# Layer-1 steps that normalise x block by block and cast their own weights, in an 8-core transformer kernel

**Trace summary.** One profiled execution on the slowest core, in us unless ns is written; L12 is line 12 of the kernel. 1 busy time (PEld: TensorE's weight loads), 2 busy tenths in 40 slices (PEclk: granted clock), 3 DMA queues, 4 the chain that ended last, 5 costly groups with the idle time before them and its releaser, 6 DMA issues.

```text
span 3744.2 us, 47312 instructions; the slowest of 8 cores (3693.2 to 3744.2 us)
## 1 busy us (share of the span) xinstructions
PE 3152.1 (84%) x15447; PEld 1415.8 (38%) x15754; DVE 1542.5 (41%) x2300; ACT 1522.3 (41%) x2149; POOL 562.9 (15%) x590
## 2 busy tenths in 40 slices
PE   0025798979797979898999999999999997999996
PEld 0012343434343434343444444343434343444443
DVE  1054434343334333434343534344343433125556
ACT  1054343434343434344434344434353443136556
POOL 1002303020212121212130303031211210000000
PEclk9976899989899999999999999999999999999998
DMA  9965436363535464533333333333424244312222
GB/s 142 116 151 163 113 107 147 112 148 123 132 131 129 138 131 140 135 136 112 133 127 110 127 132 107 134 107 119 140 97 143 100 138 157 131 68 100 91 91 96
DMA packets 105677, 463.56 MB, mean 124 GB/s; under 512 B 11424, under 2 KB 19744, under 8 KB 96032
## 3 DMA queue, kind: packets, MB, share of 16 engines
q1 hardware_dynamic: 102912, 410.77, 32.5%
q0 software_dynamic: 2528, 49.75, 10.6%
HBM read 484.59 MB, written 72.35 MB: 149 GB/s over the span
## 4 chain that ended last, share of the span: by engine, by line
PE 67%; DMA 9%; DVE 8%; ACT 6%; issue 6%; another core or an unknown queue 3%; SPq 1%; DVEq 0%; ACTq 0%
PE ps L576 30%; PE ps L595 8%; PE ps L657 7%; PE ps L761 6%; DMA w1sl<-w1s 5%; PE ps L640 4%; DMA p1x<-x 3%; PE ps L670 3%; DVE efd L1085 3%; PE ps L764 2%; PE ps L621 2%; DVE o_asm L1066 1%; ACT pT L859 1%; PE ps L681 1%
## 5 line engine op out<-in xcount | busy, mean ns | idle before, releaser
L576 PE MATMUL ps<-h2n,w1sl 128*128 128x512 bf16 x5517 | 1275.4, 384 | 152.7 <-DMA w1sl<-w1s 92.1
L576 PEld LDWEIGHTS ps<-h2n,w1sl 128*128 128x128 bf16 x5632 | 549.8, 99 | 807.2 <-issue 193.0
L657 PE MATMUL ps<-ffn,w2sl 128*128 128x512 bf16 x2730 | 657.6, 381 | 16.6 <-DMA w2sl<-w2s 8.2
L1002 DVE SCALAR_TENSOR_TENSOR ffn<-ps,c_cols,gel 128x512 bf16<-128x512 f32 x352 | 264.2, 750 | 863.9 <-PE ps L576 714.4
L846 ACT ACTIVATE gel<-ps,c_cols 128x512 bf16<-128x512 f32 x352 | 241.9, 687 | 606.6 <-PE ps L576 606.1
L657 PEld LDWEIGHTS ps<-ffn,w2sl 128*128 128x128 bf16 x2816 | 261.6, 98 | 328.1 <-issue 58.8
L859 ACT ACTIVATE pT<-ps,negm 128x1024 bf16<-128x1024 f32 (+3 forms) x312 | 325.3, 1077 | 120.5 <-PE ps L621 120.3
L556 POOL TENSOR_TENSOR efp<-yh,rs 128x512 f32<-128x512 bf16 x48 | 76.4, 1591 | 1628.3 <-DVE nb L1186 1628.3
L540 POOL TENSOR_TENSOR t<-qc,tab 128x512 f32<-128x512 bf16 x128 | 162.8, 1272 | 661.1 <-ACT qc L823 368.6
L691 PE MATMUL ps<-ident,p1xn 128*128 128x128 bf16 x256 | 32.1, 305 | 266.6 <-ACT p1xn L919 263.7
L761 PE MATMUL ps<-xnT,W 128*128 128x512 bf16 x998 | 228.5, 379 | 2.6 <-DVE yh L1074 1.2
(11 more groups left out here) (115 smaller groups left out, 3016.2 us busy)
## 6 DMA issues: line engine op xcount, KB each, us to landing
w1sl<-w1s SPq DMA_DIRECT2D x352, 512.0 KB, 3.6
w2sl<-w2s SPq DMA_DIRECT2D x128, 704.0 KB, 4.3
W<-wqks SPq DMA_DIRECT2D x48, 1024.0 KB, 7.7
w1s<-w POOLq DMA_DIRECT2D x10, 2048.0 KB, 53.2
p1x<-x SPq DMA_DIRECT2D x32, 512.0 KB, 6.2
x<-x SPq DMA_DIRECT2D x32, 512.0 KB, 3.5
out<-x SPq DMA_DIRECT2D x32, 512.0 KB, 2.6
w2s<-w POOLq DMA_DIRECT2D x4, 2816.0 KB, 108.3
```

The source lines that it names most:

```text
L576: mm = pe.matmul(out=PS[:, 2 * (k % 2) + ga, :], lhsT=w1sl[K % 4][:, kc, ga * 128:(ga + 1) * 128], rhs=h2n[:, kc, :], start=(j == 0), stop ...
L657: mm = pe.matmul(out=PS[:, c % 2, :], lhsT=w2sl[C % 2][:, fk, :], rhs=ffn[:, fk, :], start=(fk == 0), stop=(fk == PAIRS - 1))
L1002: dve.scalar_tensor_tensor(out=ffn[:, k, :], in0=PS[:, 2 * (k % 2) + 1, :], scalar=b1_c(s // NW, 1, k), in1=gel[k % 2][:], op0=ALU.add, op ...
```

**Old kernel.**

| what | value |
|---|---|
| median of 3 runs | 3754.98 us (3748.62 to 4045.43) |
| the profiled execution's own time, and its span | 3745.77 us, 3744.2 us |
| spans of the eight cores | 3693.2 to 3744.2 us |
| busy: PE, DVE, ACT, POOL | 84%, 41%, 41%, 15% |
| hardware DMA queue | 410.77 MB, 32.5% of 16 engines' span |
| software (casting) DMA queue | 49.75 MB, 10.6% of 16 engines' span |
| stretch 0 to 290 us | PE busy 27.29 us, DMA share 0.90, 142 GB/s |
| stretch 598.6 to 790.7 us (layer 1) | PE busy 172.23 us, granted clock 0.94 |
| stretch 2050 to 2220 us (layer 2) | PE busy 160.46 us, granted clock 0.99 |

**Computes.**

```python
xn = layernorm(x)                      # no weights; both branches read it
# branch 1: causal banded attention (span 256) on xn, then layernorm: s
# branch 2: two transformer layers on xn: g = silu(...)
for l in range(2):
    h = shift_token(x)                 # half of the features come from the token before
    q, k, v = split(h @ wqkv[l])       # 8 heads of 64; q, k normalised, scaled, rotated
    x = x + local_attention(q, k, v) @ wo[l]     # windows of 512, each sees the one before
    h = layernorm(shift_token(x)) * g[l] + b[l]
    a, g = split(h @ w1[l] + b1[l])    # 1024 -> 2 x 2730
    x = x + (a * gelu(g)) @ w2[l] + b2[l]
out = x_in + s * g
```

**Modification.** The prologue loads, normalises and transposes only block 0 (four tiles). Block m = n + 1 is loaded, normalised and transposed within step n of layer 1, in slots of the 22-pair loop; its transposes use the PSUM bank of the q and k transposes, and some of those move to later slots. The projection weights of layer 1's first step are cast straight into SBUF and, apart from that, cast to DRAM for the steps behind it. The pass s = 0 (the first feed-forward part) casts each w1 and w2 slice from float32 in DRAM into its ring buffer, and SyncE's queue writes it from there to the bfloat16 copy that later steps load. The casts of layer 2's weights and of W_qkv become 48 pieces, eight in each of the steps 2 to 7, issued in given slots of GpSimd's loop.

```diff
-RS_AT = {5: 0, 11: 1}
-MUL_AT = {6: 0, 7: 1, 8: 2, 9: 3, 12: 4, 13: 5, 14: 6, 15: 7}
-TR_AT = {8: 0, 9: 1, 10: 2, 11: 3, 14: 4, 15: 5, 17: 6, 18: 7}
+RS_AT = {5: 0, 13: 1}
+MUL_AT = {6: 0, 7: 1, 8: 2, 9: 3, 14: 4, 15: 5, 17: 6, 18: 7}
+TR_AT = {8: 0, 9: 1, 10: 2, 11: 3, 16: 4, 17: 5, 19: 6, 20: 7}
+P1SQ_AT = {2: 0, 3: 1, 10: 2, 12: 3}
+P1SUM_AT = {2: 0, 3: 1, 10: 2, 12: 3}
+P1XN_AT = {6: 0, 9: 1, 14: 2, 17: 3}
+P1H_AT = {7: 0, 8: 1, 10: 2, 11: 3, 15: 4, 16: 5, 18: 6, 19: 7}
+CAST_AT = (1, 4, 6, 9, 12, 14, 17, 20)
+NC_L1 = 36
+NC_W = 12
...
-    x_sb = [at(f"p1x{i}", [128, D], F32, o + 10240 + 4096 * i) for i in range(8)]
-    st = {nm: at(f"p1{nm}", [128, 32], F32, o + 43008 + 128 * i)
-          for i, nm in enumerate(("s1", "s2", "nm", "m2", "var", "nb"))}
+    x_sb = [at(f"p1x{i}", [128, D], F32, o + 10240 + 4096 * i) for i in range(4)]
+    Wv0 = at("Wv0", [128, 8, 512], BF16, o + 49152)
+    xr = [at("xr0", [128, D], F32, R2 + 16384), at("xr1", [128, D], F32, o + 60416)]
+    assert base + o + 64512 <= nc.sbuf_usable_end
+    xnb = at("xnb", [128, D], BF16, R1 + 18432)
+    junk2 = [at("junk2", [128, D], BF16, R1 + 16384), at("junk3", [128, D], BF16, R1 + 2048)]
 
...
+    def sp_wb1(sp, k):
+        sp.wait_ge(d_f1[k % 4], 16 * (k // 4 + 1))
+        sp.dma_start(out=dr["w1s"][0, k], in_=flat(w1sl[k % 4])).then_inc(d_wb1[k % 4], 16)
+
+    def sp_wb2(sp, c):
+        sp.wait_ge(d_f2[c % 2], 16 * (c // 2 + 1))
+        sp.dma_start(out=dr["w2s"][0, c], in_=flat(w2sl[c % 2])).then_inc(d_wb2[c % 2], 16)
+
...
+    def sp_x(sp, m, j):
+        X = (m - 1) * 4 + j
+        if j == 0:
+            sp.wait_ge(pe_pv, CB[m - 1])
+        if X >= 2:
+            sp.wait_ge(q1_xn, X - 1)
+        sp.dma_start(out=xr[X % 2][:], in_=dr["x"][(4 * m + j) * 128:(4 * m + j + 1) * 128, :]
+                     ).then_inc(d_xr[X % 2], 16)
+
+    def sp_spill(sp, m):
+        if m == 0:
+            sp.wait_ge(p1_ev, 4)
+        else:
+            sp.wait_ge(q1_ev, 8 * m)
+        sp.dma_start(out=dr["xnTd"][m, :, 0:4, :], in_=yl[:, :, m * WIN:(m + 1) * WIN]
+                     ).then_inc(d_sp[m % 2], 16)
+        sp.dma_start(out=dr["xnTd"][m, :, 4:8, :], in_=yh[:, :, m, 1:WIN + 1]
+                     ).then_inc(d_sp[m % 2], 16)
 
...
     def sp_prog(sp):
-        for it in range(32):
-            if it >= 8:
-                sp.wait_ge(p1_xn, it - 7)
-            sp.dma_start(out=x_sb[it % 8][:], in_=dr["x"][it * 128:(it + 1) * 128, :]
-                         ).then_inc(d_x[it % 8], 16)
-        sp_W(sp, 0, 0)
-        sp_W(sp, 0, 1)
+        for it in range(4):
+            sp.dma_start(out=x_sb[it][:], in_=dr["x"][it * 128:(it + 1) * 128, :]
+                         ).then_inc(d_x[it], 16)
         sp_tab(sp, 0)
-        sp.wait_ge(p1_ev, 32)
-        for w in range(NW):
-            sp.dma_start(out=dr["xnTd"][w, :, 0:4, :], in_=yl[:, :, w * WIN:(w + 1) * WIN]
-                         ).then_inc(d_spill, 16)
-            sp.dma_start(out=dr["xnTd"][w, :, 4:8, :], in_=yh[:, :, w, 1:WIN + 1]
-                         ).then_inc(d_spill, 16)
+        sp_spill(sp, 0)
         for s in range(-1, NSTEP):
             n = s + 1
+            m = n + 1
             if n < NSTEP:
+                if m < NW:
+                    sp_x(sp, m, 0)
+                    sp_x(sp, m, 1)
                 if s >= 0:
-                    for k in range(4, 10):
-                        sp_w1(sp, s, k)
-                sp_W(sp, n, 2)
+                    for k in range(0 if s == 0 else 4, 10):
+                        sp_w1s(sp, s, k)
+                    sp_W(sp, n, 2)
+                    for k in range(10, 12):
+                        sp_w1s(sp, s, k)
+                if m < NW:
+                    sp_x(sp, m, 2)
+                    sp_x(sp, m, 3)
...
     def pool_cast(pl, i):
-        if i < 3:
-            pl.dma_start(out=dr["wqks"][1, i], in_=dr["wqkv"][1, i]).then_inc(d_l1, 16)
-        elif i < 9:
-            a, b = (i - 3) * 4, min(PAIRS, (i - 2) * 4)
-            pl.dma_start(out=dr["w1s"][1, a:b].rearrange("k p f -> (k p) f"),
-                         in_=dr["w1"][1, a:b].rearrange("k p f -> (k p) f")).then_inc(d_l1, 16)
-        elif i < 11:
-            a = (i - 9) * 4
-            pl.dma_start(out=dr["w2s"][1, a:a + 4].rearrange("k p f -> (k p) f"),
-                         in_=dr["w2"][1, a:a + 4].rearrange("k p f -> (k p) f")
+        if i < 6:
+            hs = slice(64 * (i % 2), 64 * (i % 2) + 64)
+            pl.dma_start(out=dr["wqks"][1, i // 2, hs], in_=dr["wqkv"][1, i // 2, hs]
                          ).then_inc(d_l1, 16)
+        elif i < 28:
+            pl.dma_start(out=dr["w1s"][1, i - 6], in_=dr["w1"][1, i - 6]).then_inc(d_l1, 16)
+        elif i < 36:
+            pl.dma_start(out=dr["w2s"][1, i - 28], in_=dr["w2"][1, i - 28]).then_inc(d_l1, 16)
         else:
-            pl.dma_start(out=dr["wqs"][i - 11], in_=dr["W_qkv"][i - 11]).then_inc(d_wqs, 16)
+            rr, q = divmod(i - 36, 4)
+            qs = slice(32 * q, 32 * q + 32)
+            pl.dma_start(out=dr["wqs"][rr, qs], in_=dr["W_qkv"][rr, qs]).then_inc(d_wqs, 16)
+
+    def pool_w1(pl, k):
+        if k >= 4:
+            pl.wait_ge(pe_w1, 2 * (k - 3))
+            pl.wait_ge(d_wb1[k % 4], 16 * (k // 4))
+        pl.dma_start(out=flat(w1sl[k % 4]), in_=dr["w1"][0, k]).then_inc(d_f1[k % 4], 16)
+
+    def pool_w2(pl, c):
+        if c >= 2:
+            pl.wait_ge(pe_w2, c - 1)
+            pl.wait_ge(d_wb2[c % 2], 16 * (c // 2))
+        else:
+            pl.wait_ge(pe_a, 12)
+        pl.dma_start(out=flat(w2sl[c % 2]), in_=dr["w2"][0, c]).then_inc(d_f2[c % 2], 16)
+
+    def pool_rot(pl, n, i):
+        I = n * 8 + i
+        q4 = qc[i % 2][:].rearrange("p (h t c) -> p h t c", t=2, c=32)
+        t4 = t2[:].rearrange("p (h t c) -> p h t c", t=2, c=32)
+        ta = tab[:, 2 * (i // 4), i % 4, :]
+        tb = tab[:, 2 * (i // 4) + 1, i % 4, :]
+        pl.wait_ge(a_cp, I + 1)
+        if I:
+            pl.wait_ge(v_ra, I)
+        pl.tensor_tensor(out=t1[:].rearrange("p (h d) -> p h d", d=DH),
+                         in0=qc[i % 2][:].rearrange("p (h d) -> p h d", d=DH),
+                         in1=ta.unsqueeze(1).to_broadcast([128, 8, DH]),
+                         op=ALU.mult).then_inc(p_t1, 1)
+        for t in range(2):
+            pl.tensor_tensor(out=t4[:, :, t, :], in0=q4[:, :, 1 - t, :],
+                             in1=tb[:, 32 * t:32 * t + 32].unsqueeze(1)
+                             .to_broadcast([128, 8, 32]),
+                             op=ALU.mult).then_inc(p_t2, 1)
 
...
         for t, nm in CONSTS:
             pl.dma_start(out=flat(t), in_=dr[nm]).then_inc(d_const, 16)
+        for r, t in enumerate((W[0], W[1], Wv0)):
+            pl.dma_start(out=flat(t), in_=dr["wqkv"][0, r]).then_inc(d_Wf, 16)
+        pool_wo(pl, 0)
         for r in range(3):
             pl.dma_start(out=dr["wqks"][0, r], in_=dr["wqkv"][0, r]).then_inc(d_cq, 16)
-        pool_wo(pl, 0)
-        for g in range(6):
-            a, b = g * 4, min(PAIRS, g * 4 + 4)
-            pl.dma_start(out=dr["w1s"][0, a:b].rearrange("k p f -> (k p) f"),
-                         in_=dr["w1"][0, a:b].rearrange("k p f -> (k p) f")
-                         ).then_inc(d_c1[g], 16)
-        for g in range(2):
-            pl.dma_start(out=dr["w2s"][0, 4 * g:4 * g + 4].rearrange("k p f -> (k p) f"),
-                         in_=dr["w2"][0, 4 * g:4 * g + 4].rearrange("k p f -> (k p) f")
-                         ).then_inc(d_c2[g], 16)
+        for k in range(4):
+            pool_w1(pl, k)
...
-            if 1 <= n <= 7:
-                pool_cast(pl, 2 * n - 2)
-                if 2 * n - 1 < 14:
-                    pool_cast(pl, 2 * n - 1)
...
+            for k in range(PAIRS):
+                if k in UNIT_AT and UNIT_AT[k] < 8:
+                    pool_rot(pl, n, UNIT_AT[k])
+                if s == 0 and k + 4 < PAIRS:
+                    pool_w1(pl, k + 4)
+                if 2 <= n < NW and k in CAST_AT:
+                    pool_cast(pl, (n - 2) * 8 + CAST_AT.index(k))
+            if s == 0:
+                for c in range(8):
+                    pool_w2(pl, c)
...
         for ga in range(2):
+            if ga == 1 and s + 2 < NW and k in P1H_AT:
+                pe_p1(pe, s + 2, k)
...
-        if tt == 0:
-            pe.wait_ge(d_W[r % 2], 16 * (2 * n + 1 + (r == 2)) if r % 2 == 0 else 16 * (n + 1))
+        if n == 0:
+            pe.wait_ge(d_Wf, 48)
+        elif tt == 0:
+            pe.wait_ge(d_W[r % 2], 16 * (2 * n - 1 + (r == 2)) if r % 2 == 0 else 16 * n)
+        src = Wv0 if n == 0 and r == 2 else W[r % 2]
...
+    def pe_p1(pe, m, k):
+        h = P1H_AT[k]
+        X = (m - 1) * 4 + h // 2
+        pe.wait_ge(q1_xn, X + 1)
+        if h:
+            pe.wait_ge(q1_ev, (m - 1) * 8 + h)
+        nt = len([q for q in TR_AT if q < k])
+        if nt:
+            pe.wait_ge(v_tr, (m - 1) * 8 + nt)
+        for q in range(4):
```

(266 more changed lines are left out.)

59 lines of the change are left out of this document (13 added, 46 removed).

**Forecast.** Bounds: TensorE's initial wait for normalised x, and layer 1's steps, slowed mostly by w1 loads behind large casts. 3755 - 255 (start) + 35 (step 1) - 70 (steps 2 to 7) = 3465 us, range 3405 to 3550.

**After the run.** Run time went down by 4.0%.

The changed kernel takes 3596.6 us (median of 5). Against the kernel before the ratio is 0.9604, 95% interval 0.9578 to 0.9630: faster by 4.0%, where the forecast of 3465 us (3405 to 3550) stood for 7.7%.

What follows compares the result with a forecast made beforehand.

Steps and rivals of the forecast that it cites:

- the mark at 165: Start of the kernel: the first feed-forward part's first pair ends at about 165 us instead of 421, 255 us less.
- The term of 100: Layer 1's steps 2 to 7: lose the stall, six times 17 us, put at 100, of which 30 are given back.
- The rival named in the forecast: Transposes sharing a PSUM bank make TensorE wait 45 us in each of seven steps; about 3815 us; slower given 0.02.
- the stall: Layer 1's steps: w1 loads held up by large casts, mostly why steps are 192 us apart against layer 2's 175.
- the step itself: Layer 1's first step: about 80 us after 72 us of casts, plus some 15 for block 1's uncovered normalisation.
- 35 us for a pass: Step 1: casting 15 MB (121 us), writing 17 MB back (about 50) and loads (15) exceed its 178 us; 35 added.

**Why the kernel gained 158 us and not 290.**

**Main cause of the gain: the prologue is gone.** Before, TensorE waited 263.7 us in total for 32 tiles of normalised x. With four tiles ahead the first pair of feed-forward products ends at 214 us instead of 421. The forecast had this mechanism right and put the mark at 165. With nothing but the casts of layer 2's weights and of W_qkv changed in the kernel before, the mark stays at 417.

**Main cause of the shortfall: the casts of layer 2's weights were broken up but not spread, and the work of a block in the loop was priced too low.** The forecast said that steps 2 to 7 of layer 1, the six passes with these casts, would lose 100 us of stalls and give 30 back. They ended 13 us slower than before. The parts were measured one at a time:

- Spread over a step's 22 pairs of w1 products by a wait in each slot, and with nothing else changed in the kernel before, the 48 pieces shorten these six passes by 92 us on the slowest core (1153.0 to 1060.8), by 75 in the mean of the eight, and the kernel by 78. The term of 100 is right in kind, for pieces that are spread, and 8 to 25 too high; the 92.1 us of waits for w1 that the forecast named are those of the whole kernel, of which 78.0 lie in these passes.
- In the changed kernel four of each step's eight pieces leave within 2 us. In the second of these passes w1 loads then take up to 23.9 us to land, and TensorE's waits for w1 in the six passes are 59.5 us, after 78.0 before. With one wait per slot they fall to 1.2 us, the passes take 42 us less, and the kernel 3549 to 3550 us instead of 3597. This is the step that failed: the forecast priced the casts as spread, and only their slots are. Slots pace an engine only while it has something to wait for, and GpSimd's last rotation lies in slot 10.
- A block's work in the loop costs 12.7 us in each of five steps, 63 in all, where the forecast allowed 30 for it, bank handovers and casts together. TensorE waits 36.6 us of this in the five steps for the normalised tile and for evictions of the shared PSUM bank (26.6, 8.4 and 1.6), and is busy 29.8 us longer (866.5 after 836.7): 15.8 us are the transposes of the blocks, the rest goes with a granted clock of 0.96 to 0.98 in these steps instead of 0.99 to 1.00. The rival named in the forecast, that these waits would eat everything at 45 us a step, is the right mechanism at under a third of that size.

Against the forecast this is 42 us for the burst, 33 for the block and 8 for the stall, the 83 us that are missing in these passes. The three measured steps (92 less, 63 more, 42 more) are differences along one chain of four kernels, so that their sum of 13 is no further evidence. In the mean of the undisturbed cores the block and the burst come out almost the same, 62 and 43 us.

**The first step.** The forecast let 9 MB of casts pass in 72 us and then 95 us for the step, 80 for itself and 15 for its uncovered normalisation. x of block 1 sat behind these casts until 87.5 us, 15 us longer, and from there to the end of the first pair it was 126.5 us, 31 us more than 95. With 5 MB of the casts issued after the rotations, x is in use at 45.6 us, the same 126.4 us follow, and the time falls to 3553.7 us (ratio to before 0.9491). So the term that failed most is the step itself. TensorE's timelines show where, before:

```profile
301.41 1.49 PE L595 MATMUL ps<-W,yl 128*128 128x512 bf16 x3 [2.65 <-DVE yh L1137]
...
339.62 1.86 PE L595 MATMUL ps<-W,yl 128*128 128x512 bf16 x4 [2.18 <-DMA W<-wqks]
```

and after:

```profile
122.99 1.91 PE L676 MATMUL ps<-Wv,yl 128*128 128x512 bf16 x4
```

Before, the step's q and k products start at 301.4 us and its v products at 339.6; the 80 us match the 81 from there to the mark at 421.0, without the q and k products. After, the v products start at 123.0 us and the pair ends 91 us later, 10 more than before. The other 35.5 us, from x in use to the v products, hold the statistics and scaling of the first tile (TensorE starts at 99.96), the transposes and the 24 of 64 q and k products that are left there: 15 us was too little.

**Pass 0.** The forecast added 35 us for a pass that casts its own weights, writes them back and loads a block of x; measured were 35 (177.7 to 212.3 us). This is the pass of the first feed-forward part. Part of the match is luck: the transfers that the forecast added up, 121, 50 and 15 us, are only 8 us more than the 178 of before, and the rest of the 35 was judgement. The DMA engines were 83% busy in it, 46% before, and the chain of waits runs through w1, x and twice w2:

```profile
259.29 9.71 DMA w1sl<-w
269.48 9.47 DMA xr<-x
...
319.06 14.83 DMA w2sl<-w
...
342.38 14.34 DMA w2sl<-w
```

**What was the rival.** That SyncE's queue, held 12 us a step for a normalised tile ahead of w1 loads, made the stall: with the last x load of a block moved behind two w1 loads, TensorE still waited 48.5 us for w1 in these passes and the time was 3583.6 us, not separable from 3596.6. Spread pieces and late casts together, with this reordering, give 3510.8 us.

**What stays open.** Why the burst costs less in the last of these passes, where no block is loaded and normalised: on the slowest core TensorE waits 2.8 us for w1 there (179.9 us, from 1412.77 to 1592.67), but on the other cores the pass takes up to 187.0 us, and 176.9 to 179.3 with spread pieces. The 8 us that the changed kernel loses behind the six passes: the rest of the kernel takes 1991.6 to 1994.3 us on the cores of before, 1997.3 to 2005.5 changed, and 1994.3 to 2000.2 with the spread pieces as the only change, so that part of the loss comes without the blocks. And why the granted clock is lower in the steps with a block.

**What to carry to other kernels.**

A slot in an engine's program is not a time: look in the timeline at when the issues leave, and give each paced transfer a wait on the work that is to pace it (one wait was worth 46 to 48 us here). Put nothing into a casting queue ahead of a small load that the next step needs at once: 5 MB of early casts cost 42 us. And price work moved into a loop with spare engine time by its handovers: here about 13 us a step, although VectorE and ScalarE were under half busy.

**What the runs showed of the hardware that was not expected.**

A 512 KB load on the hardware queue took 55.6 us to land while casts from GpSimd were queued, and 6.1 us in the median of the 28 loads of its kind. The trace's summary of the x loads of blocks 1 to 7:

```profile
DMA to landing us min/median/max: 3.6/6.1/55.6
```

The Trainium skill, "DMA: Bandwidth & Descriptors", section "SWDGE vs HWDGE vs iDMA", says that software and hardware descriptors go to different queues inside each DMA engine, and that the engine goes round between them. The trace agrees that the queues are separate: in the first 100 us the packets of the software queue took 68.4% of the 16 engines' time, those of the hardware queue 15.6%. In what order an engine served the two no run here shows. The delay came from the casts: with 5 MB of them moved away the longest landing of an x load in that stretch is 14.3 us.

A stall of TensorE costs more than its length: behind the 10.17 us wait for w1 eight matmuls took 3.57 us instead of 1.89. The granted clock was 1.00, the full 2.4 GHz, from 692.2 to 695.8 us, ahead of the wait, 0.50, the level of 1.2 GHz, from 706.0 to 709.6, behind it, and 0.90 from 709.6 to 713.0. The waits for w1 are not what lowers the clock of a whole step with a block: it is 0.96 to 0.97 in the changed kernel, 0.96 to 0.98 with the pieces spread and the waits gone, and 0.99 to 1.00 in the kernel before with spread pieces and no block in the loop.
